# Four gated blocks in one launch: a new order of work inside the steps of the first half, and keys and values moved into its first two steps

## What was changed

The lists of A0, F0, A1 and ROUTE are written anew for TensorE, VectorE, ScalarE and GpSimd: entries change their place inside a step, and some their slot. In A0 the second half of the keys goes to the other bank of its pair, and so does the first half of the transposed output (`AT0`). The keys and values of A1 are made by TensorE in steps 0 and 1 of A0 (`early_kv`), in other banks (`KV_BANK`); their weights are loaded later, in a transfer of their own. The scatter of ROUTE comes one step later, so ROUTE has a lag of 2 and the pipeline one step more. Arithmetic is as before. The four `stages` tables below are, in order, those of GpSimd, ScalarE, TensorE and VectorE.

```diff
-PACK_FIRST = dict(ctxT=N, wkT_1=P, wkT_3=P, wvT_13=2 * P, ident=P, ones=P, causal=P, hmask=GH, bk_3=1, bq_3=1, gates=8, x=N)
+PACK_FIRST = dict(ctxT=N, ident=P, ones=P, causal=P, hmask=GH, bk_3=1, bq_3=1, gates=8, x=N, wkT_1=P, wkT_3=P, wvT_13=2 * P)
...
+AT0 = dict(xt=0, k0=0, k1=1, q0=1, q1=1, v0=0, v1=0, ot0=0, ot1=1, y=1, q=1, ot=0)
...
-LAG = [3, 2, 3, 1, 3, 3, 3, 3, 3]
+LAG = [3, 2, 3, 2, 3, 3, 3, 3, 3]
...
-PLAN = (steps_of({F0: 4, A0: 0, A1: 8, ROUTE: 12})
+PLAN = (steps_of({F0: 4, A1: 8, ROUTE: 12, A0: 0})
...
+        KV_BANK = (T_BANK + O_BANK, S_BANK + T_BANK)
...
             load_att0(2)
+            sp.dma_start(packed[0][:, end:], packs[0][:, end:]).then_inc(kv_loaded, 16)
             load_att0(3)
...
             stages = {
-                A0: [[(0, rs, A0)], [], [], []],
-                F0: [[(0, rs, F0)], [], [], []],
-                A1: [[(0, rs, A1)], [(0, mask_keys, A1, kT_1)], [], []],
-                ROUTE: [[(0, rs, ROUTE)], [], [], [(1, scatter)]],
+                A0: [[], [None, (0, rs, A0)], [], [None]],
+                F0: [[(0, rs, F0)], [None, None, None, None, None], [], []],
+                A1: [[(0, rs, A1)], [], [], [None, (0, mask_keys, A1, kT_1)]],
+                ROUTE: [[None, (0, rs, ROUTE)], [], [None, None, None, (2, scatter)], [None, None]],
...
             stages = {
-                A0: [[(2, exps, A0, 3), (2, probsT_sb, A0, 2), (0, k_sb, 0)],
-                     [(1, exps, A0, 0), (2, probsT_sb, A0, 3), (0, k_sb, 1)],
-                     [(0, xt_sb, A0), (1, exps, A0, 1), (1, probsT_sb, A0, 0), (0, q_sb0, 0)],
-                     [(1, exps, A0, 2), (1, probsT_sb, A0, 1), (0, q_sb0, 1)]],
-                F0: [[(1, up_sb)], [], [None, None, (0, xq_sb, F0), (1, hq_sb, F0)], [None, (0, half_gate)]],
-                A1: [[(2, exps, A1, 3), (2, probsT_sb, A1, 2)],
-                     [(3, ot_sb, A1), (1, exps, A1, 0), (2, probsT_sb, A1, 3)],
+                A0: [[(1, early_kv_sb, 0), (1, early_kv_sb, 2), (2, exps, A0, 3), (2, probsT_sb, A0, 2), (0, k_sb, 0)],
+                     [None, (2, probsT_sb, A0, 3), None, (1, exps, A0, 0), (0, k_sb, 1)],
+                     [(0, xt_sb, A0), (1, exps, A0, 1), None, (1, probsT_sb, A0, 0), (0, q_sb0, 0), (1, early_kv_sb, 3)],
+                     [(1, exps, A0, 2), (1, probsT_sb, A0, 1), (0, q_sb0, 1), (0, early_kv_sb, 1)]],
+                F0: [[(1, half_gate), (1, up_sb), None], [], [None, (0, xq_sb, F0), None, (1, hq_sb, F0)], []],
+                A1: [[None, (2, exps, A1, 3)],
+                     [(3, ot_sb, A1), (2, probsT_sb, A1, 2), None, (1, exps, A1, 0), (2, probsT_sb, A1, 3), None],
...
-                for c in range(4):
+            def early_kv(it, c):
+                if it.rep == 0:
+                    pe.wait_ge(kv_loaded, 16)
                     kv(0, c)
...
             stages = {
-                A0: [[(1, row_scores0, 0), (2, probsT, A0, 2), (3, ot0, 1), (2, pv, A0, 1), (0, proj0, 'k', 0)],
-                     [(2, probsT, A0, 3), (0, proj0, 'k', 1), (3, y0), (2, pv, A0, 2), (0, xt, A0), (2, ot0, 0)],
-                     [(1, probsT, A0, 0), (1, row_scores0, 1), (0, proj0, 'v', 0), (0, proj0, 'q', 0), (2, pv, A0, 3)],
-                     [(1, probsT, A0, 1), (0, proj0, 'v', 1), (0, proj0, 'q', 1), (1, pv, A0, 0)]],
+                A0: [[(1, row_scores0, 0), (3, ot0, 1), (2, probsT, A0, 2), None, (2, pv, A0, 1), None, (1, early_kv, 2), None, None, (0, proj0, 'k', 0)],
+                     [(2, probsT, A0, 3), (0, proj0, 'k', 1), (3, y0), (0, xt, A0), (2, pv, A0, 2), (2, ot0, 0), (1, early_kv, 3)],
+                     [(1, row_scores0, 1), None, (1, probsT, A0, 0), (0, proj0, 'v', 0), None, (2, pv, A0, 3), (0, proj0, 'q', 0)],
+                     [(1, probsT, A0, 1), None, (0, proj0, 'v', 1), (0, proj0, 'q', 1), (1, pv, A0, 0), (0, early_kv, 1), None, (0, early_kv, 0)]],
                 F0: [[(2, y_ffn, F0, tern['downT']), (1, up, F0, 'up', tern['upT'][:, :], xqT)],
                      [],
                      [None, None, (0, xt, F0), (1, ht, F0)],
-                     [None, (0, up, F0, 'gate', tern['gateT'][:, :], xqT)]],
-                A1: [[(1, scores, A1, 0), (2, probsT, A1, 2), (2, pv, A1, 1), (3, ot, A1)],
-                     [(1, scores, A1, 1), (2, probsT, A1, 3), (2, pv, A1, 2), (3, y, A1)],
-                     [(1, scores, A1, 2), (1, probsT, A1, 0), (2, pv, A1, 3), (0, xt, A1)],
+                     [(0, up, F0, 'gate', tern['gateT'][:, :], xqT), None]],
+                A1: [[(1, scores, A1, 0), (3, ot, A1), (2, probsT, A1, 2), (2, pv, A1, 1)],
+                     [(1, scores, A1, 1), (2, probsT, A1, 3), None, (3, y, A1), (2, pv, A1, 2)],
+                     [(1, scores, A1, 2), (1, probsT, A1, 0), (2, pv, A1, 3), None, (0, xt, A1)],
                      [(1, scores, A1, 3), (1, probsT, A1, 1), (0, q, A1), (1, pv, A1, 0)]],
-                ROUTE: [[(1, logits)], [None, None, None, None, (1, places)], [(0, xt, ROUTE)], []],
+                ROUTE: [[(1, logits), None], [None, None, None, None], [None, (0, xt, ROUTE)], [(1, places)]],
...
             stages = {
-                A0: [[[(1, shifted, A0, 0), (0, ln_stats, A0)], (2, norm0, 1), (3, ot_sb0, 1)],
-                     [[(1, shifted, A0, 1), (0, ln, A0), (0, weights)], (3, resid, A0), (2, norm0, 2), (2, ot_sb0, 0)],
-                     [(1, shifted, A0, 2), (0, v_sb, 0), (2, norm0, 3)],
-                     [(1, shifted, A0, 3), (0, v_sb, 1), (1, norm0, 0)]],
+                A0: [[None, [(1, shifted, A0, 0), (0, ln_stats, A0)], (3, ot_sb0, 1), (2, norm0, 1)],
+                     [None, [(1, shifted, A0, 1), (0, ln, A0), (0, weights)], (3, resid, A0), (2, norm0, 2), (2, ot_sb0, 0)],
+                     [(1, shifted, A0, 2), None, None, (0, v_sb, 0)],
+                     [(1, shifted, A0, 3), (0, v_sb, 1), (2, norm0, 3), (1, norm0, 0), None]],
                 F0: [[(2, resid_q, F0), (0, ln_stats, F0)], [[(1, hid0), (0, ln_quant, F0)]], [], []],
-                A1: [[[(1, shifted, A1, 0), (0, ln_stats, A1)]],
-                     [[(1, shifted, A1, 1), (0, ln, A1)], (3, resid, A1)],
-                     [(1, shifted, A1, 2)],
-                     [[(1, shifted, A1, 3), (2, norm, A1)]]],
-                ROUTE: [[(0, ln_stats, ROUTE), (1, choose)], [(0, ln, ROUTE), (1, row_numbers)], [], []],
+                A1: [[[(0, ln_stats, A1), (1, shifted, A1, 0)]],
+                     [(0, ln, A1), (1, shifted, A1, 1)],
+                     [None, None, (1, shifted, A1, 2), (3, resid, A1), None, None, None, None, (2, norm, A1)],
+                     [None, (1, shifted, A1, 3)]],
+                ROUTE: [[(0, ln_stats, ROUTE), (1, choose)], [(0, ln, ROUTE), None], [], [(1, row_numbers)]],
```

More of the change, by code:

```diff
@@ L307, in build @@
         rows_loaded, mask0_loaded, mask1_loaded = sem("rows_loaded"), sem("mask0_loaded"), sem("mask1_loaded")
-        lens_loaded = sem("lens_loaded")
+        lens_loaded, kv_loaded = sem("lens_loaded"), sem("kv_loaded")
         expert_loaded = [sem(f"expert_loaded{e}") for e in range(NE)]
@@ L393, in _ @@
         def _(sp):
-            cut = sum(PACK_FIRST.values()) - N
+            end = sum(PACK_FIRST.values()) - 4 * P
+            cut = end - N
             sp.dma_start(packed[0][:, 0:cut], packs[0][:, 0:cut]).then_inc(loaded[0], 16)
@@ L401, in _ @@
             load_att0(0)
-            sp.dma_start(packed[0][:, cut:], packs[0][:, cut:]).then_inc(loaded[5], 16)
+            sp.dma_start(packed[0][:, cut:end], packs[0][:, cut:end]).then_inc(loaded[5], 16)
             load_att0(1)
@@ L578, in k_sb @@
                 wait(act, A0, "kps", it, c + 1)
-                evac(kz[:, it.k, 512 * c:512 * c + 512], bank[R_BANK[0]][:, :], A0, "k_sb")
+                evac(kz[:, it.k, 512 * c:512 * c + 512], bank[R_BANK[AT0[f"k{c}"]]][:, :], A0, "k_sb")
             def q_sb0(it, c):
                 wait(act, A0, "qps", it, c + 1)
-                evac(qT[:, it.k, 512 * c:512 * c + 512], bank[R_BANK[1]][:, :], A0, "q_sb")
+                evac(qT[:, it.k, 512 * c:512 * c + 512], bank[R_BANK[AT0[f"q{c}"]]][:, :], A0, "q_sb")
             def q_sb(it, layer):
@@ L683, in kv_sb @@
                 if c < 2:
-                    act.activation(kT[:, half, :].rearrange("p b t -> p (b t)"), bank[c][:, :],
+                    act.activation(kT[:, half, :].rearrange("p b t -> p (b t)"), bank[KV_BANK[n][c]][:, :],
                                    ACT.Identity if kw else ACT.Copy, **kw).then_inc(kv_act, 1)
                 else:
-                    act.activation(va[:, half, :, 0:DK], bank[c][:, :].rearrange("p (b h n) -> p b h n", b=4, h=H),
+                    act.activation(va[:, half, :, 0:DK], bank[KV_BANK[n][c]][:, :].rearrange("p (b h n) -> p b h n", b=4, h=H),
                                    ACT.Copy).then_inc(kv_act, 1)
@@ L696, in prepare, with early_kv_sb @@
                 act.activation(tanh_g[:, :], col["gates"], ACT.Tanh).then_inc(gates_ready, 1)
```

(37 more changed lines are left out.)

## The program it belongs to

```python
# x, ctx: (8, 128, 128) float32: 8 batch items of 128 tokens, width 128; layer norm over the last axis
x = x + tanh(g_xattn[0]) * attention0(layernorm(x), ctx, mask_bf0)   # 16 heads of 64, causal
x = x + tanh(g_ffn[0])   * ffn0(layernorm(x))        # rows quantised, ternary weights, silu(gate) * up, 512 wide
x = x + tanh(g_xattn[1]) * attention1(layernorm(x), ctx, mask_ik0)   # 16 heads of 8
x = x + tanh(g_ffn[1])   * moe(layernorm(x))         # 8 experts, top 2, capacity 269 rows
x = x + tanh(g_xattn[2]) * attention2(layernorm(x), ctx, lens)       # 1 head of 128
x = x + tanh(g_ffn[2])   * ffn2(layernorm(x))        # ternary weights, gelu, norm of the hidden row
x = x + tanh(g_xattn[3]) * attention3(layernorm(x), ctx)             # 16 heads of 8, biases
x = x + tanh(g_ffn[3])   * ffn3(layernorm(x))        # ternary weights, squared relu
# attention: softmax(q k^T / sqrt(d) + mask) v, heads joined, times w_o
```

## The kernel as it stood

| | |
|---|---|
| time, median of 3 runs | 516.53 us (513.0 to 519.35) |
| the profiled execution: time / span | 514.63 us / 512.8 us |
| granted TensorE clock, mean | 0.924 |
| TensorE busy | 430.0 us (84%) |
| VectorE busy | 336.4 us (66%) |
| ScalarE busy | 275.1 us (54%) |
| GpSimd busy | 141.6 us (28%) |
| chain that ended last | TensorE 65%, VectorE 15%, ScalarE 7%, GpSimd 6%, issue 6%, DMA 2% |

### Its profile

One profiled execution on the slowest core, in us unless ns is written; L12 is line 12 of the kernel. 1 busy time (PEld: TensorE's weight loads), 2 busy tenths in 40 slices (PEclk: granted clock), 3 DMA queues, 4 the chain that ended last, 5 costly groups with the idle time before them and its releaser, 6 DMA issues.

```text
span 512.8 us, 8536 instructions
## 1 busy us (share of the span) xinstructions
PE 430.0 (84%) x2872; PEld 338.2 (66%) x2886; DVE 336.4 (66%) x1001; ACT 275.1 (54%) x565; POOL 141.6 (28%) x257
## 2 busy tenths in 40 slices
PE   5799899898897789889996799727779999999733
PEld 4587787787786566667786488515556777777722
DVE  1386876886976867757876122236757677888674
ACT  3343345454455356645562265323877889888553
POOL 3180010010120222204434300078552234442252
PEclk9999999999999999979998699955999999999655
DMA  8970000000000020000000223111000000000000
GB/s 312 411 283 2 1 1 2 1 1 1 1 3 0 1 106 20 1 0 12 12 17 20 88 78 116 43 36 37 11 1 2 2 1 0 2 6 6 7 10 15
DMA packets 8570, 21.41 MB, mean 42 GB/s; under 512 B 1376, under 2 KB 4689, under 8 KB 8401
## 3 DMA queue, kind: packets, MB, share of 16 engines
q1 hardware_dynamic: 7505, 18.78, 10.3%
q0 software_dynamic: 1024, 2.10, 1.4%
HBM read 14.00 MB, written 6.88 MB: 41 GB/s over the span
## 4 chain that ended last, share of the span: by engine, by line
PE 65%; DVE 15%; ACT 7%; issue 6%; POOL 6%; DMA 2%; POOLq 0%; DVEq 0%; ACTq 0%; another core or an unknown queue 0%
PE bank L821 9%; PE bank L847 8%; PE bank L829 7%; PE bank L866 4%; PE bank L843 4%; PE bank L805 3%; PE bank L861 3%; PE bank L984 3%; PE bank L992 3%; PE bank L946 2%; PE bank L957 2%; POOL moe_rows L528 2%; PE bank L935 2%; PE bank L788 2%; DVE prob L1218 2%
## 5 line engine op out<-in xcount | busy, mean ns | idle before, releaser
L1214 DVE TENSOR_REDUCE mx<-bank 128x4 f32<-128x512 f32 x96 | 65.8, 685 | 45.3 <-PE bank L821 29.7
L479 POOL TENSOR_SCALAR rstd<-mv 128x1 f32<-128x1 f32 x48 | 10.1, 211 | 241.7 <-DVE mv L1174 240.3
L561 ACT ACTIVATE probT<-bank 128x512 f32<-128x512 f32 x96 | 56.9, 592 | 34.0 <-PE bank L829 31.7
L569 ACT ACTIVATE prob<-prob 128x512 f32<-128x512 f32 x96 | 60.0, 625 | 25.7 <-DVE prob L1218 25.1
L847 PEld LDWEIGHTS bank<-va,probT 128*128 128x128 f32 x512 | 65.8, 199 | 3.0 <-issue 2.9
L1218 DVE TENSOR_TENSOR prob<-bank,mx 128x512 f32<-128x512 f32 x96 | 65.3, 681 | 1.6 <-PE bank L829 0.3
L829 PE MATMUL bank<-pack,prob 128*128 128x128 f32 x384 | 59.8, 279 | 5.2 <-ACT sg L637 1.4
L847 PE MATMUL bank<-va,probT 128*128 128x9 f32 x512 | 63.8, 252 | 0.3
L829 PEld LDWEIGHTS bank<-pack,prob 128*128 128x128 f32 x384 | 46.7, 147 | 25.5 <-issue 22.2
L821 PE MATMUL bank<-moe_rows,qz 128*128 128x512 f32 x64 | 34.2, 618 | 0.1
L821 PE MATMUL bank<-kz,qz 128*128 128x512 f32 x64 | 32.6, 599 | 1.4 <-issue 1.4
(11 more groups left out here) (230 smaller groups left out, 944.9 us busy)
## 6 DMA issues: line engine op xcount, KB each, us to landing
yrows_d<-moe_rows SPq DMA_DIRECT2D x2, 1510.0 KB, 19.2
pack<-pack_d SPq DMA_DIRECT2D x5, 512.0 KB, 8.2
pack<-pack_d SPq DMA_DIRECT2D x1, 2112.0 KB, 14.8
expert<-experts_d SPq DMA_DIRECT2D x4, 514.0 KB, 9.2
pack<-experts_d SPq DMA_DIRECT2D x4, 514.0 KB, 4.6
xrows_d<-moe_rows SPq DMA_DIRECT2D x1, 1080.0 KB, 17.9
moe_rows<-xrows_d SPq DMA_DIRECT2D x8, 135.0 KB, 3.0
yrows_d<-o_n SPq DMA_DIRECT2D x8, 135.0 KB, 1.8
```

What stands on the lines that cost most here:

```text
L561: act.activation(dst, src, ACT.Identity if kw else ACT.Copy, **kw).then_inc(E[layer][name].sem, 1)
L569: act.activation(prob[:, g % 2, :], prob[:, g % 2, :], ACT.Exp, scale=float(DK0 if layer == A0 else DK) ** -0.5).then_inc(E[layer]["probs" ...
L1214: yield from do(dve.tensor_reduce(m, src, AX.X, ALU.max))
```

## A guess before measuring

The prediction took TensorE to bound the kernel up to the routing. Gains of 2 us at the start, 6.5 in feed-forward steps and 3 in routing, less 2.5 for new waits, made 9: from 516.5 to 507.5 us, range 499 to 516.

## Measured

Run time went down by 2.7%.

The changed kernel takes 500.54 us (median of 4 runs, 499.89 to 501.26) beside 515.14 us for the kernel before (median of 4, 513.0 to 519.35): 14.6 us less. The ratio is 0.9729, 95% interval 0.9684 to 0.9774; every ratio here counts fast runs alone, so it is not exactly the quotient of the two medians. That is faster by more than 2%. The profiled execution has a span of 498.4 us, 14.4 less than before, at nearly the same mean granted clock (0.922 beside 0.924).

A forecast was written before the change was run, and what follows sets the result against it.

The forecast's parts named there:

- TensorE bounds these steps: Up to the routing: TensorE works 18.34 of 20.20 us in a step, so removing waits gains at most its idle time.
- Moving the second attention's keys and values behind the first projections: At the start: 3.78 + 3.04 us of work moves back; the first layer norm limits the gain to about 2 us.
- The steps with the feed-forward layer give half of their idle time: About five full steps idle 1.86 us each and the fullest 4.24; half of it gained, about 6.5 us.
- new waits: Costs of the new order and bank placing, such as the output projection's wait for an eviction: 2.5 us subtracted.
- The feed-forward layer's earlier gate product: In feed-forward steps: gate product issued earlier, its eviction a step later, against the 4.9 us waits on the quantised row.
- The transposed output gets its own bank: In feed-forward steps: addresses the 3.3 us of waits on the normalised output, as part of the 6.5 us.
- the strongest way to end slower: Output projection waits 0.8 us in eight steps, VectorE's reordering gains nothing, late scatters delay expert inputs 2 us: 525 us.
- The routing's end gains 3 us: Between 272 and 286 us: scatters a step later free the last inverse root; half of 6.75 us idle, 3 us.

## Afterwards

### Why the prediction was right in direction and range, and short in size

In step t of the pipeline the first attention works on item t, the feed-forward layer on item t-4, the second attention on t-8 and the routing on t-12. A step is measured here from its first scores to the next step's. The full steps 5 to 7 hold the first attention and the feed-forward layer.

The prediction was 507.5 us, with a range of 499 to 516 us and faster by over 2% at 0.42. Measured were 500.54 us: within the range, near its lower end. The gain was 14.6 us, where 9 were forecast. So the point forecast was 1.7% faster, and of the chances the larger one, 0.52, stood on a change within 2%; measured was 2.7%. The range held partly because errors of both signs met: the steps in the middle gave far more than was counted, and the start and the routing less.

**The main cause.** It is the new order of the first attention's work, TensorE's list above all, together with the two places of its PSUM banks. With the first attention's lists and banks put back, the kernel took 511.63 us (ratio 0.9938 to the kernel before, against 0.9729), and the three full steps took 60.6 us as before, in place of 56.7. With TensorE's list alone put back these steps took 60.7 us, with the banks alone 58.4, and with VectorE's list alone 57.2. The kernel with TensorE's old list took 512.44 us (ratio 0.9977), but part of that goes with a lower clock (0.907 to 0.913 in its executions, 0.918 to 0.925 in the changed kernel's). What has no lowered clock in it is the 6.1 us that it lost in steps 1 to 7.

The full step can be accounted for wait by wait. Before, TensorE waited 1.10 us ahead of the transposed output, 0.46 us behind the quantised row's transpose and 0.25 us for the second key half: 1.81 of its 1.86 us idle. The new order puts a product or a transpose that is ready between each transpose and the matmul that needs its bank; with TensorE's old list in the new banks, two waits of 0.46 us stand there. The new banks exchange the 1.10 and 0.25 us for one wait of 0.94 us ahead of the output projection. With both, this wait is nearly all that is left of the step's idle time, 0.99 us:

```profile
111.38 2.02 PE L895 MATMUL bank<-pack,oT 128*128 128x128 f32 x16 [0.94 <-ACT kz L565]
```

The two need each other. The full step takes 20.1 to 20.3 us with the old lists in old or new banks, 19.3 to 19.6 with the new lists in the old banks, and 18.7 to 19.0 with both new.

TensorE's busy time falls too, from 18.44 to 18.01 us in the step, with the same matmuls. The first group behind a wait is shown longer than one that follows directly: the second key half took 1.16 us behind its wait, and 1.06 without one. So a removed wait gave back about 1.5 times its own length: 1.3 us a step, from 0.87 us of waits.

The Trainium skill says on its page "TensorE: Matmul & The Clock Gate", section "Step-by-step: what each phase is for", that matmuls stay in program order, and only weight loads are pulled ahead. The trace agrees: with TensorE's old list two waits of 0.46 us stand in each full step, ahead of matmuls that the new list has run by then.

**Point by point.**

- *TensorE bounds these steps, and the gain is idle time removed.* Right in the main. The first 286 us became 271.5, with the same matmuls. Some of it was busy time (0.43 us in a full step), which the forecast took as fixed.
- *Moving the second attention's keys and values behind the first projections gains 2 us, as the first layer norm is what they wait for.* Wrong in sign: it costs about 2.4 us. With the keys put back ahead of step 0 and all else new, step 0 took 18.5 us in place of 20.9, and the kernel 498.05 us. Two things were left out. First, the work was free where it stood, and it is not free now: its two key products stand between the first projections and the first scores, 1.7 us. Second, each matmul's duration was taken as given. With the keys first, TensorE worked from 5.80 us to 14 us without a gap and was at 2.4 GHz for the value and query projections. Moved, it did 3.75 us of work, waited 2.40 us, and did its next projections largely at 1.2 GHz (granted clock 0.78 in the 7.8 us that followed): 1.2 us. A start that is 0.56 us earlier gives part of it back. The Trainium skill says on its page "TensorE: Matmul & The Clock Gate", section "What's actually happening", that the slower rate is the default and activity lifts it. The trace agrees: 1.91 us against 1.05 for the same eight matmuls.

  Nor was the layer norm what held the start before. Its result was ready at 13.71 us, but TensorE transposed it at 15.71, behind two waits for ScalarE's evictions of the first layer's two key halves, which shared a bank:

```profile
13.36 0.35 DVE L1189 TENSOR_SCALAR xn<-pack,mv,rstd 128x128 f32<-128x128 f32 x1 [0.97 <-POOL rstd L481]
13.77 1.16 PE L866 MATMUL bank<-pack 128*128 128x128 f32 x8 [0.69 <-ACT kz L561]
...
15.71 0.30 PE L788 MATMUL bank<-pack,xn 128*128 128x128 f32 x1 [0.78 <-ACT kz L561]
```

  In the new banks, with the keys first, this transpose came at 13.69 us. So nearly 2 us were to be had at the start, but from the banks and not from the move: step 0 took 20.2 us before, and 18.5 in that kernel.
- *The steps with the feed-forward layer give half of their idle time, 6.5 us, less 2.5 for new waits.* This is the mis-sized term. Counted were 4.0 us; from step 4 to step 12 the gain was 10.5 us (159.6 to 149.1). Three full steps gave 3.9 us where 0.5 x 3 x 1.86 = 2.8 was counted, since a wait costs more than its idle time. Steps 8 to 10 gave 5.2 us. The forecast took one of them as fuller of idle time than the rest, at 4.24 us; in fact steps 8 and 9 had 3.7 and 4.2. (Its sum is also rounded down: 0.5 x (5 x 1.86 + 4.24) is 6.8, and there are three full steps and not five.)
- *The feed-forward layer's earlier gate product addresses the wait on the quantised row.* Wrong in place. With only that layer's lists put back the full steps stayed at 19.0 us and the kernel took 502.91 us. By the trace it is worth 1.3 us in steps 8 to 10 and some 1.5 us in steps 11 and 12. In steps 8 to 10 the first attention's VectorE order did more: put back alone, it made these steps 5.5 us longer, one lowering of the clock (about 1.6 us) included, and the kernel took 505.18 us.
- *The transposed output gets its own bank.* Right, and for a reason that the row hid. The profile named VectorE's reciprocal as the releaser, but that is not what TensorE waited for. The timeline of the kernel before, a full step:

```profile
111.33 1.16 PE L866 MATMUL bank<-pack 128*128 128x128 f32 x8 [0.25 <-ACT kz L561]
...
115.85 0.34 DVE L1197 SCALAR_TENSOR_TENSOR pack<-bank,tanh_g,pack 128x128 f32<-128x128 f32 x1
...
116.18 0.16 DVE L1241 RECIPROCAL rden<-bank 128x4 f32<-128x4 f32 x1
...
116.33 0.63 PE L876 MATMUL bank<-pack,o_n 128*128 128x128 f32 x4 [1.10 <-DVE rden L1241]
...
119.64 1.12 PE L861 MATMUL bank<-pack 128*128 128x512 f32 x2 [0.46 <-ACT xqT L561]
```

  L866 is the second key half, L876 the transposed output and L861 the value projection behind the quantised row's transpose. The residual addition ends at 116.19 us, and TensorE starts 0.14 us later, when the reciprocal has not ended. With only the banks put back, a wait of 1.06 us at this place returned, and the kernel took 506.3 us.
- *The output projection's wait for the second key half, the strongest way to end slower, at 0.8 us a step.* The wait came, with 0.94 us. It did not decide, because the transposed output's 1.10 us went for it.
- *The routing's end gains 3 us, as the inverse root no longer queues behind the scatters.* The mechanism was right. Before, GpSimd's inverse roots began at 278.07 and 282.26 us, each straight behind a scatter; now they run ahead of one. The size was 1.9 us. With the routing's lists alone put back, the stretch took 25.0 us in place of 23.7, and the time did not move (500.9 us).
- *What the forecast did not count.* Steps 1 to 3 gave 1.2 us by the new order, and steps 13 to 15 gave 1.8. Of the latter, by an estimate, 1.4 us are luck: before, a lowering of the clock reached into step 13 (granted clock 0.88), and now none does.

In the traces the parts nearly add up. Up to the fourth attention's keys, the kernel with the first attention's lists and banks put back lost 10.6 us, with the second attention's lists and the order of turns 5.4, with the feed-forward layer's lists 1.2 and with the routing's 0.5, and with the keys put back it gained 2.1: 15.6 us in sum, beside 14.7, with short lowerings of the clock (about 1.6 us each) falling into some of these executions and not into others. The measured times give more for the second attention (507.96 us, 7.4 above the changed kernel), but three of these four executions ran at a lower clock. Inside the first attention the parts do not add up: its banks alone lost 6.4 us, its VectorE list 5.1 and its TensorE list 13.4 (some 8 of them by an estimate the clock's), where all together lost 10.6. Each was fitted to the others, and one put back meets partners that no longer suit it.

### What to carry to other kernels

Where an in-order engine is the bound, write down one steady step of it with the wait ahead of each instruction, and put ready work between a producer and its consumer, or move one of them to another bank; here 0.9 us less of waits in a step gave 1.3 us. Take the releaser that a profile names as a guess: look which instruction ended just before the start, and whether a bank that it held is the reason. Do not move TensorE work out of an otherwise idle start without asking where it lands and what then brings the clock up: here the keys cost nothing where they stood, and moving them cost 2.4 us. Where one part is put back, compare the granted clocks before the times: here a mean clock of 0.91 in place of 0.92 came with several us.

### What the runs showed of the hardware

- The same sixteen 128x128 fp32 matmuls of the key projection took 3.75 us as TensorE's first work and 1.95 us behind 6 us of other matmuls. With the keys moved and a gap of 2.40 us behind the first work, the granted clock was 0.78 from 13.1 to 20.9 us; with the keys first it was 1.00 from 13.7 to 18.5.
- The profile's row of the granted clock can read 1.00 in the first work of an execution that is slow all the same. With TensorE's list put back it read 1.00 from 13.0 to 21.9 us, where four 128x512 matmul records took a mean of 1.09 us; in the kernel with the keys first they took 0.64.
- A matmul group behind a wait is shown longer: eight key matmuls 1.16 us behind a wait of 0.25 us, 1.06 without. In a full step with 0.87 us less of waits TensorE's busy time was 0.43 us shorter; that all of it comes from this was not tried.
- Eight of the ten traced executions have a lowering of TensorE's clock somewhere in steps 8 to 13, in other steps in other kernels: 0.89 in step 11 of the changed kernel, 0.90 in step 10 with VectorE's list put back. The run with TensorE's old list had the longest (0.74 in 20.3 us and 0.82 in 18.7 us), beginning at the end of a wait of 2.7 us. What sets them off was not tried.
